# Experts' gather and norm moved into the recurrence's projection loop; SiLU as one function and norms in PSUM in the delta stage

**Profiler page.** How to read it: one execution, slowest core, us unless ns; L and a number is a source line. 1 busy time by engine, 2 the same in 40 slices (tenths; PEclk the granted TensorE clock), 3 DMA queues, 4 the chain that set the end, 5 groups by cost and what they waited for, 6 DMA issues and landing times. The chain is left out here.

```text
span 3322.2 us, 70395 instructions
## 1 busy us (share of the span) xinstructions
PE 2364.1 (71%) x29970; PEld 1488.5 (45%) x29971; DVE 1677.5 (50%) x2238; ACT 1244.0 (37%) x1744; POOL 378.3 (11%) x245
## 2 busy tenths in 40 slices
PE   5762177787567776088885796577777667776998
PEld 2321166676434334056553443365555533433443
DVE  4771722165735665311113434999889544765112
ACT  2662122255255654023331354233333234444332
POOL 1773000000001221300002100000000000222000
PEclk9885589798688988599997898665555578888999
DMA  3115055100010002400001233212110030000000
GB/s 124 76 76 153 11 116 124 68 1 1 26 45 1 0 1 104 166 24 28 28 28 48 85 145 132 56 46 69 45 45 18 19 121 29 0 0 0 13 13 25
DMA packets 200433, 175.24 MB, mean 53 GB/s; under 512 B 43120, under 2 KB 170688, under 8 KB 199648
## 3 DMA queue, kind: packets, MB, share of 16 engines
q1 hardware_dynamic: 197088, 162.79, 16.0%
q0 software_dynamic: 3072, 8.39, 0.8%
HBM read 101.90 MB, written 69.21 MB: 52 GB/s over the span
## 5 line engine op out<-in xcount | busy, mean ns | idle before, releaser
L1859 PE MATMUL moeC_ps_h<-moe_W,top_x_stream 128*128 x320 | 150.0, 612 | 44.4 <-ACT top_x_stream L1910 44.4
L399 PE MATMUL recB_ps_e<-recB_prod,recB_pick_head 128*32 128x224 f32 (+7 forms) x2048 | 128.2, 419 | 68.4 <-DVE recB_prod L625 66.4
L625 DVE TENSOR_TENSOR recB_prod<-recB_aq,recB_decayed 128x2048 f32<-128x2048 f32 (+14 forms) x120 | 163.6, 1363 | 16.1 <-DVE recB_decayed L619 0.5
L1958 DVE TENSOR_TENSOR top_x_stream<-moeC_ps_y,top_x_stream 128x256 f32<-128x256 f32 x40 | 17.0, 425 | 287.6 <-PE moeC_ps_y L1878 287.6
L1878 PE MATMUL moeC_ps_y<-moe_W,top_x_stream 128*128 x640 | 146.4, 382 | 2.6 <-ACT top_x_stream L1923 2.6
L1878 PEld LDWEIGHTS moeC_ps_y<-moe_W,top_x_stream 128*128 128x128 f32 x640 | 122.7, 192 | 36.5 <-issue 21.5
L450 PE MATMUL recB_ps_scan<-recB_R,recB_ZT 64*32 64x32 f32 x4096 | 101.9, 259 | 46.8 <-ACT recB_R L530 20.8
L399 PEld LDWEIGHTS recB_ps_e<-recB_prod,recB_pick_head 128*32 128x32 f32 x2048 | 76.7, 155 | 100.6 <-issue 83.1
L530 ACT ACTIVATE recB_R<-recB_ps_scan 64x512 f32<-64x512 f32 x128 | 69.8, 592 | 133.4 <-PE recB_ps_scan L437 133.4
L450 PEld LDWEIGHTS recB_ps_scan<-recB_R,recB_ZT 64*32 64x32 f32 x4096 | 91.6, 179 | 62.7 <-issue 51.3
L3110 PE MATMUL ffn_ps_h<-top_x_stream,later_w_fc 128*128 (+1 forms) x256 | 114.3, 605 | 5.0 <-ACTq L3141 5.0
(11 more groups left out here) (507 smaller groups left out, 5494.1 us busy)
## 6 DMA issues: line engine op xcount, KB each, us to landing
moe_W<-in_L_ffn_w SPq DMA_DIRECT2D x16, 1024.0 KB
sorted_in<-top_zeros SPq DMA_DIRECT2D x1, 5120.0 KB, 26.9
top_x_stream<-sorted_in SPq DMA_DIRECT2D x40, 128.0 KB, 2.0
sorted_out<-top_x_stream SPq DMA_DIRECT2D x40, 128.0 KB, 1.7
top_x_stream<-in_x SPq DMA_DIRECT2D x1, 4096.0 KB
del_vb<-delA_vb SPq DMA_DIRECT2D x8, 512.0 KB, 2.7
del_q<-delA_y_q SPq DMA_DIRECT2D x8, 512.0 KB, 3.5
del_k<-delA_y_k SPq DMA_DIRECT2D x8, 512.0 KB, 4.3
```

What stands on the lines that cost most here:

```text
L399: mm = nc.tensor.matmul(out[rows32(2 * odd + a)], pick_head[:, b, :], two[:, :, C2 * b + a, :, odd, 1:1 + CH - d], start=(b == 0), stop=(b ...
L625: nc.vector.tensor_tensor(out[:, :, :, 0:1 + L], both(aq_in[q][:])[:, :, :, d - 1:CH], decayed[:, :, 0:1 + L].unsqueeze(1).to_broadcast([P ...
L1859: mm = nc.tensor.matmul(ps_h[q][:, 512 * n:512 * n + 512], rowsT[:, q, c, :], W1[:, ds(e, 1), c, 512 * n:512 * n + 512].rearrange("p e f - ...
```

**Old kernel.**

| | before |
|---|---|
| Median of 3 runs | 3331.58 us (3326.59 to 3332.76) |
| Profiled execution | 3324.01 us, span 3322.2 us |
| PE busy | 2364.1 us, 71% |
| DVE busy | 1677.5 us, 50% |
| ACT busy | 1244.0 us, 37% |
| POOL busy | 378.3 us, 11% |
| Granted clock of PE, mean | 0.802 |

**Reference program.**

```python
# layer 0 attention, inputs of the delta rule
q = _short_conv(hidden_states @ Wq.T, conv_q)          # 4 taps, then SiLU
k = _short_conv(hidden_states @ Wk.T, conv_k)
v_direct = _short_conv(hidden_states @ Wv.T, conv_v)
beta = sigmoid(hidden_states @ Wb.T)                   # q and k are L2-normed by head, k and v times beta
...
# layer 0 experts: each token goes to one expert; then its result goes back to its place
out_sorted = alpha * y + (1.0 - alpha) * xs            # y = xs + expert(xs)
x = _layernorm(x + out_sorted[inv])
...
# layer 1 recurrence, its inputs
q = silu(x @ Wq); k = l2_norm(silu(x @ Wk)); v = x @ Wv
log_f = log_sigmoid(x @ Wf1 @ Wf2); gamma = -sigmoid(x @ Wgamma)
a = k * gamma * exp(log_f)                             # and sigmoid(x @ Wog1 @ Wog2) for later
```

**Patch.** The stage moeD is gone. The tokens' rows, their places and factors live in a phase of their own around the experts and the recurrence's projections, and the projection loop (recA) gathers rows three tiles deep, mixes and norms the rows of tile n + 2 and n + 1 on VectorE and ScalarE (inverse root by logarithm and exponential in place of root and reciprocal) and turns tile n + 1 on TensorE in slot 3, behind the projection of the output gate. In the delta stage's first pass SiLU is one ScalarE function; the inverse norms are written back into PSUM; the products of q and k with them move from GpSimd to VectorE, which runs three taps of the next tile, ends this tile, and then runs the last tap.

```diff
+            def gather(n):
+                if n >= GATHERED:
+                    pool.wait_ge(x_turned, n - GATHERED + 1)
+                for k, j in enumerate(chunks_of(n)):
+                    nc.gpsimd.indirect_dma_start(GY[n % GATHERED][:, k, :], None, sorted_out,
+                                                 bass.IndirectOffsetOnAxis(pos[:, j:j + 1], 0)).then_inc(gathered[n % GATHERED], 16)
+
+            gather(0)
...
+            for n in range(2, TILES):
+                gather(n)
...
+            def turn(n, s):
+                pe.wait_ge(normed, n + 1)
+                for k in range(TC):
+                    for c in range(C2):
+                        mm = nc.tensor.transpose(slot[s][:, c, P * k:P * k + P], GY[n % GATHERED][:, k, P * c:P * c + P], ident[:])
+                mm.then_inc(x_turned, 1)
...
+            fold()
+            turn(0, 0)
+            pe.wait_ge(kq_loaded, 16 * 2)
             for n in range(TILES):
+                pe.wait_ge(x_copied, n + 1)
                 if n:
...
-                    fold()
                     pe.wait_ge(folded, 3)
                 project(n, 2, "f")
-                if n:
-                    pe.wait_ge(read["ga"], n)
                 project(n, 3, "ga")
                 pe.wait_ge(read["k"], n + 1)
                 project(n, 0, "og")
+                if n + 1 < TILES:
+                    pe.wait_ge(read["ga"], n + 1)
+                    turn(n + 1, 3)
...
+            def log_var(n):
+                act.wait_ge(aggr_done, n + 1)
+                nc.scalar.activation(rstd[:, chunks(n)], MV[:, chunks(n), 1], ACT.Ln, bias=epsb[:, 0:1]).then_inc(x_ln_done, 1)
+
+            def inverse_root(n):
+                act.wait_ge(x_ln_done, n + 1)
+                nc.scalar.activation(rstd[:, chunks(n)], rstd[:, chunks(n)], ACT.Exp, scale=-0.5).then_inc(rstd_done, 1)
+
+            def stream(n, s):
+                act.wait_ge(x_turned, n + 1)
+                nc.scalar.activation(X[:, :, NT * n:NT * n + NT], slot[s][:], ACT.Copy).then_inc(x_copied, 1)
+
+            log_var(0)
+            inverse_root(0)
+            stream(0, 0)
+            log_var(1)
+            inverse_root(1)
...
+                if n + 1 < TILES:
+                    stream(n + 1, 3)
...
+                if n + 2 < TILES:
+                    log_var(n + 2)
                 act.wait_ge(ln_done, n + 1)
                 nc.scalar.activation(norm, norm, ACT.Exp, scale=-0.5, bias=norm_bias[:, 0:1]).then_inc(norm_done, 1)
+                if n + 2 < TILES:
+                    inverse_root(n + 2)
...
+            def add(n):
+                rows = GY[n % GATHERED]
+                dve.wait_ge(gathered[n % GATHERED], 16 * TC * (n // GATHERED + 1))
+                for k, j in enumerate(chunks_of(n)):
+                    ins = nc.vector.tensor_scalar(rows[:, k, :], rows[:, k, :], alpha[:, j:j + 1], None, ALU.mult)
+                ins.then_inc(scaled, 1)
+                dve.wait_ge(scaled, n + 1)
+                nc.vector.scalar_tensor_tensor(out=XTM[:, chunks(n), :], in0=XTM[:, chunks(n), :], scalar=2.0,
+                                               in1=rows[:], op0=ALU.mult, op1=ALU.add).then_inc(doubled, 1)
+                dve.wait_ge(doubled, n + 1)
+                for j in chunks_of(n):
+                    ins = nc.vector.bn_stats(stats[:, j, :], XTM[:, j, :])
+                ins.then_inc(stats_done, 1)
+                dve.wait_ge(stats_done, n + 1)
+                for j in chunks_of(n):
+                    ins = nc.vector.bn_aggr(MV[:, j, :], stats[:, j, :])
+                ins.then_inc(aggr_done, 1)
+
+            def norm(n):
+                dve.wait_ge(rstd_done, n + 1)
+                for k, j in enumerate(chunks_of(n)):
+                    ins = nc.vector.tensor_scalar(GY[n % GATHERED][:, k, :], XTM[:, j, :], MV[:, j, 0:1], rstd[:, j:j + 1],
+                                                  ALU.subtract, ALU.mult)
+                ins.then_inc(normed, 1)
+
             nc.vector.memset(norm_bias[:], 0.5 * LOG_SCALE * float(np.log(2.0)))
+            add(0)
+            norm(0)
...
+            add(1)
...
+                if n + 1 < TILES:
+                    norm(n + 1)
                 dve.wait_ge(read["ga"], n + 1)
                 nc.vector.scalar_tensor_tensor(out=buf["sgf"][b][:], in0=buf["sg"][b][:], scalar=-1.0, in1=buf["f"][b][:],
                                                op0=ALU.mult, op1=ALU.mult).then_inc(sgf_done, 1)
+                if n + 2 < TILES:
+                    add(n + 2)
...
-        with Phase(nc, "moeD") as pd:
-            GY = W1[:].rearrange("p e c f -> p (e c f)")[:, 0:CH * D].rearrange("p (j d) -> p j d", d=D)
-            ps_f = [pd.ps(f"ps_f{b}", [P, C2, NT]) for b in range(2)]
...
                 def finish(n, i, b, last):
-                    for key in "kq":
-                        pool.wait_ge(sig_done[key], n + 1)
-                        nc.gpsimd.tensor_tensor(y[key][b][:], y[key][b][:], sig[key][:], ALU.mult).then_inc(silu_done[key], 1)
-                    for key in "kq":
-                        pool.wait_ge(rn_done[key], n + 1)
-                        nc.gpsimd.tensor_tensor(y[key][b][:], y[key][b][:], nrm[key][:], ALU.mult).then_inc(unit[key], 1)
                     pool.wait_ge(unit["k"], n + 1)
                     pool.wait_ge(beta_done, n + 1)
                     nc.gpsimd.tensor_tensor(kb[b][:], y["k"][b][:], beta[b][:], ALU.mult).then_inc(kb_done, 1)
...
-                        if key == "v":
-                            act.wait_ge(silu_done["v"], n + 1)
-                        nc.scalar.activation(sig[key][:], y[key][b][:], ACT.Sigmoid).then_inc(sig_done[key], 1)
+                        vals = VD[:, :, ds(i, 1), PAD + NT * b:PAD + NT * b + NT].rearrange("p c i t -> p c (i t)")
+                        nc.scalar.activation(vals if key == "v" else y[key][b][:], y[key][b][:], ACT.Silu).then_inc(silu_done[key], 1)
...
-                        act.sem_inc(sem, 1)
-                        nc.scalar.activation(nrm[key][:], nrm[key][:], ACT.Exp, scale=-0.5).then_inc(rn_done[key], 1)
+                        nc.scalar.activation(src[:], nrm[key][:], ACT.Exp, scale=-0.5).then_inc(rn_done[key], 1)
...
-                    for j in range(TAPS):
+                    taps(n, b, range(0, TAPS - 1))
+
+                def taps(n, b, which):
+                    for j in which:
...
+                def last_tap(n, i, b):
+                    taps(n, b, range(TAPS - 1, TAPS))
                     for key in "kqv":
                         dve.wait_ge(conv_step[key], n * TAPS + TAPS)
                     dve.sem_inc(conv_read, 1)
 
                 def finish(n, i, b, last):
-                    dve.wait_ge(sig_done["v"], n + 1)
+                    dve.wait_ge(silu_done["v"], n + 1)
                     vals = VD[:, :, ds(i, 1), PAD + NT * b:PAD + NT * b + NT].rearrange("p c i t -> p c (i t)")
-                    nc.vector.tensor_tensor(vals, y["v"][b][:], sig["v"][:], ALU.mult).then_inc(silu_done["v"], 1)
-                    dve.wait_ge(silu_done["v"], n + 2)
                     dve.wait_ge(beta_done, n + 1)
                     nc.vector.tensor_tensor(vb[b][:], vals, beta[b][:], ALU.mult).then_inc(vb_done, 1)
-                skewed(dve, begin, finish)
+                    for key in "kq":
+                        dve.wait_ge(rn_done[key], n + 1)
+                        src, sem = slot_full(dve, n, "ss" + key, last)
+                        nc.vector.tensor_tensor(y[key][b][:], y[key][b][:], src[:], ALU.mult).then_inc(unit[key], 1)
+                        dve.wait_ge(unit[key], n + 1)
+                        dve.sem_inc(sem, 1)
+
+                begin(0, 0, 0)
+                last_tap(0, 0, 0)
+                with dve.Fori(0, BATCH - 1) as i:
+                    begin(i * 2 + 1, i, 1)
+                    finish(i * 2, i, 0, False)
+                    last_tap(i * 2 + 1, i, 1)
+                    begin(i * 2 + 2, i + 1, 0)
+                    finish(i * 2 + 1, i, 1, False)
+                    last_tap(i * 2 + 2, i + 1, 0)
+                begin(TILES - 1, BATCH - 1, 1)
+                finish(TILES - 2, BATCH - 1, 0, False)
+                last_tap(TILES - 1, BATCH - 1, 1)
+                finish(TILES - 1, BATCH - 1, 1, True)
...
-        expert_stage(nc, X, ones_mean, ident, w, sorted_in, sorted_out, zeros_written)
-        o_dram, g_dram = recurrence_stage(nc, X, ones_mean, ident, w)
+        with Phase(nc, "mix") as ph:
+            tokens = TokenRows(ph)
+            expert_stage(nc, X, ones_mean, ident, w, sorted_in, sorted_out, zeros_written, tokens)
+            planes = recurrence_inputs(nc, X, ident, w, sorted_out, tokens)
```

More of the change, by code:

```diff
@@ L56, in block, with recurrence_inputs @@
         return self.ctx.enter_context(self.nc.Block())
-def recurrence_stage(nc, X, ones_mean, ident, w):
+def recurrence_inputs(nc, X, ident, w, sorted_out, tokens):
     HEADS, HD = 16, D // 16
     LOG_SCALE = 40.0
```

(57 more changed lines are left out.)

**Effect.** Run time went down by 2.3%.

| | before | after |
|---|---|---|
| Median | 3330.72 us (4 runs) | 3255.65 us (4 runs, 3250.41 to 3256.49) |
| Ratio | | 0.9774, 95% interval 0.9759 to 0.979 |
| Span of the profiled execution | 3322.2 us | 3248.7 us |
| POOL busy | 378.3 us | 240.8 us |
| ACT busy | 1244.0 us | 1258.8 us |

The account below looks back on a forecast made before the run. The prediction held that both stages stand between barriers of all engines, so their gains reach the end: 3331.6 less 30 (experts' tail) and 25 (delta's first pass) gives about 3277 us, range 3250 to 3302.

Parts of the forecast that it names:

- The first projection 44 us earlier: Experts' tail: the recurrence's first projection needs only the first 512 tokens, so it starts near 1815, 44 us earlier.
- TensorE bounds the projection loop, so the other transposes are paid for: Projection loop: the other seven groups of transposes cost 1.6 us each, giving back some 11 us.
- The values' weights beside the gathers, 3 us lost: Projection loop: weights of the values' projection now load beside the gathers, costing 3 us.
- The delta stage's first pass, 25 us: Delta's first pass: norm products on VectorE take about 1.2 us each; with the end's saving, 25 us gained.
- kb starved by the last tap, its store and then the taps as the new bound of a tile: Delta's first pass: kb on GpSimd about 5.4 us, then 2.3, store 4.6, taps 11, products 2.4: about 26.
- About 26 us a tile and 18 for seven tiles: Delta's first pass: a tile falls from 28.9 to about 26 us, two to three us on each of seven tiles.
- The 7 us behind the last tile's exponential: End of delta's first pass: 7 us less after the last tile's exponential, part of the 25 us.

**Why the prediction was right, and where it was wrong.**

The kernel became 75 us faster (ratio 0.9774) for two causes. The larger is the experts' tail: the recurrence's first projection now waits for 512 tokens' rows, not for 4096 tokens, a barrier and weights, and starts 22.7 us behind the experts' last matmuls in place of 67.0, a gain of 44.3. The other is that SiLU became one function of ScalarE in the delta stage's first pass, which became 28.3 us shorter. With SiLU alone of that stage's changes (and a second buffer for the norms that it needs) the kernel took 3256.0 us, with all of them 3255.65, and with all but SiLU 3322.1.

SiLU as one function took two products off GpSimd and one off VectorE. With it alone a tile fell from 28.0 to 25.5 us, by the rows through VectorE's product: without it kb (k times beta, on GpSimd) took 2.3 us in place of 3.3, and its store landed 3.2 us behind it in place of 4.6. GpSimd's two counted behind the last tile, where ScalarE had stood 7.64 us for the first of them. Neither was tried apart, so which product counts where is read from the traces and not shown by a run.

- The first projection 44 us earlier: right, step by step. It measured 44.3, and the kernel with this half alone was 39 us faster (3285.92 against 3325.04).
- TensorE bounds the projection loop, so the other transposes are paid for: right, PE is busy 150 of 150 us there. The size was wrong. The prediction priced a group of eight at 1.6 us, 11 us in all, from a row in which one had taken 1.9 "mostly at the low clock". Inside the loop the granted clock is 1.00 and a tile became 0.9 us longer; doing the transposes twice added another 0.89 for each. That is 6 us.
- The values' weights beside the gathers, 3 us lost: not seen. The first rows came 6.6 us after the first gather was issued (1765.04 to 1771.65), as before (1796.80 to 1803.38). Instead the first tile became shorter: from the key's to the gate's first matmul 19.5 us before, 15.8 after, since the small weights are folded in the wait for the rows. So the loop as a whole is 2.0 us longer, where 14 were forecast. These 12 us are most of the 20 by which the forecast missed.
- The delta stage's first pass, 25 us: the size was close (28.3), the loop before was read rightly, and what would shorten it was wrong. The prediction named GpSimd's product of k with the norm, 9 us under VectorE's taps, and the wait of 6.8 for kb's store; the trace bears this loop out, as the taps, the end of that product, the product of q, kb and the store add up to the 28 us of a tile (28.9 was one turn's). But it drew the gain from moving the norms' products and gave SiLU no part but an extra table load. With both of its links left in place (9.04 and 7.71 us in the trace) and only SiLU changed, the whole gain is there. Moving the norms' products to VectorE without SiLU costs 6 us a tile more than before (34.3 against 28.0), as the sigmoid's product of k then falls under the taps and takes 10.08 us, and ScalarE waits 8.30 for it. That 25 came near 28.3 is in part luck.
- kb starved by the last tap, its store and then the taps as the new bound of a tile: wrong. kb starts at once and takes 2.36 us, its store is waited for 0.79. VectorE waits 4.70 us for ScalarE's exponential. The PSUM slots are a link of the new loop: freed sooner, a tile takes 23.9 us, not 25.2, though the stage ends only 3.9 us earlier and the kernel's time does not show it (3255.5).
- About 26 us a tile and 18 for seven tiles: near, 25.2 and 16.9 for six. The 7 us behind the last tile's exponential were 2.3 (271.0 to 293.8 before, 245.05 to 265.5 after), since with no taps left GpSimd's products took 2.33 us each already. The first tile gave 10.0 instead, its kb starting at 75.9 in place of 85.9.

The Trainium skill, "SBUF — State Buffer", section "SBUF: two separate sides", says that VectorE and GpSimd share one pair of ports as an exclusive lock, which a VectorE operation holds also when it has two inputs in SBUF, and that the loser waits for the whole instruction. The traces agree that the product is held up: the same one on GpSimd takes 2.33 us alone and 9 to 10 beside a row of taps. But it waits for more than one instruction. In six tiles with SiLU alone it started earlier against the taps each time, ended 2.2 us behind the last of them every time, and so took from 3.99 to 12.26 us. With the norms in PSUM kb beside VectorE's product of q took 2.36 us, and with them in SBUF 3.26, with the next two taps at 3.51 in place of 1.96.

The price of SiLU's own table is in the rows: a load of 1.28 us before each tile's first SiLU, 10.3 us for eight. The Trainium skill, "ScalarE activation tables: per-element evaluation and per-set limits", section "What a function is on this engine", puts one load at 1283 ns, and this trace agrees. It lies in the loop that bounds a tile now.

**What to carry to other kernels.**

Where several engines work in order on one loop, follow one turn from engine to engine, at each step to what ended the wait, until the pieces add up to the turn. An engine's own work and waits always add up to the turn and prove nothing; a wait beside the chain costs nothing, however long. An instruction can cost through what it pushes together behind it, here a product and four stores. And the last turn of a loop can have another bound than the ones before it. A stage that changes layout for the next one can run inside the next one's loop at the price of the bounding engine's share alone, here 0.9 us a tile against 44 us of head start; take that share from rows at the clock of the place where it will run. Move work away from GpSimd in the right order: half the move can put the rest under VectorE's work and lose.

**What the runs showed of the hardware that had not been expected.**

- A product on GpSimd found no gap in a row of VectorE's taps: it ended 2.2 us behind the last tap, whether it had started 1.8 or 10.0 us before the taps ended (3.99 and 12.26 us long).
- Whether VectorE's second operand lies in PSUM or SBUF changes what GpSimd takes beside it: kb 2.36 or 3.26 us, and VectorE's taps behind it 1.96 or 3.51.
- kb's store of 512 KB landed 4.5 us after its issue where it was the fourth within 2.1 us (before), 4.3 as the third within 1.0 (after), and 3.0 where it was issued 1.8 us behind the one ahead of it (SiLU alone); medians of eight.
- With the PSUM slots freed sooner a tile took 1.3 us less, and the stage ended only 3.9 us earlier. The beta projection, for which TensorE waits 3.7 us each time, took 45.6 us in place of 40.1 for seven tiles, at a granted clock of 0.80 in place of 0.87 from 60 to 250 us. Whether the clock or the later first tile came first wasn't tried.
